# Interaction and MLP tower of a recommendation model: three chunks of pairs in layer 1 in place of four, the last tile's products in two passes, dense features loaded transposed

**Profile.** The page is one execution under the profiler, slowest core; times in us unless marked ns, Lnnn a source line. Parts: engine busy times, 40 slices in busy tenths (PEclk is TensorE's granted clock), DMA queues, the critical chain, the costliest instruction groups (busy, mean ns, idle before and its releaser), DMA issues.

```text
span 109.3 us, 2670 instructions
## 1 busy us (share of the span) xinstructions
PE 103.0 (94%) x1058; PEld 89.7 (82%) x1058; DVE 72.3 (66%) x150; ACT 62.2 (57%) x144; POOL 66.8 (61%) x74
## 2 busy tenths in 40 slices
PE   4999999999999999999999999959999999979992
PEld 4757787888888887999988989939998999869980
DVE  5689999999999999993299497002990321960011
ACT  4393144998992964847296694512994044962030
POOL 3777777777877777777777777777777600021000
PEclk9999999999999999999999999999999999999999
DMA  0799999665375899222121222211222100001000
GB/s 24 241 264 274 276 255 259 187 195 172 94 224 139 205 365 343 75 53 62 53 57 48 73 67 58 65 50 48 66 59 68 48 24 6 0 0 28 0 0 1
DMA packets 8103, 12.36 MB, mean 113 GB/s; under 512 B 2354, under 2 KB 3788, under 8 KB 8091
## 3 DMA queue, kind: packets, MB, share of 16 engines
q1 hardware_dynamic: 5978, 7.98, 25.9%
q0 software_dynamic: 2112, 4.22, 15.1%
HBM read 11.98 MB, written 0.00 MB: 110 GB/s over the span
## 4 chain that ended last, share of the span: by engine, by line
POOL 38%; PE 29%; issue 12%; DVE 9%; DMA 7%; SPq 2%; ACT 0%
POOL rows L254 38%; PE ps L664 8%; PE ps_g L635 6%; DVE gram L293 6%; PE ps L684 5%; PE ps_t L664 4%; DMA gram<-side 3%; PE ps_t L609 2%; DVE side L295 2%; DMA rows<-tbl,ids_sb 2%; SPq L198 2%; PE ps_g L684 2%; DMA ids_sb<-ids 2%; PE ps L697 1%; PE ps L534 1%
## 5 line engine op out<-in xcount | busy, mean ns | idle before, releaser
L254 POOL DMA_INDIRECT rows<-tbl,ids_sb x64 | 64.7, 1011 | 20.7 <-issue 19.2
L315 DVE TENSOR_SCALAR masks<-pick_ids,row_no 125x1024 fp32r<-125x1024 f32 x42 | 29.7, 764 | 0.1
L293 DVE COPY gram<-ps_g 26x64 f32<-26x64 f32 x64 | 13.9, 217 | 16.7 <-PE ps_g L635 15.7
L566 PE MATMUL ps_g<-masks,table_hi 125*128 125x512 f32 x56 | 22.3, 399 | 0.0
L568 PE MATMUL ps_g<-masks,table_lo 125*128 125x512 f32 x56 | 21.9, 391 | 0.0
L293 ACT COPY gram<-ps_g 26x64 f32<-26x64 f32 x64 | 13.5, 210 | 9.5 <-PE ps_g L635 8.6
L402 ACT CAST table_hi<-table 125x1024 fp32r<-125x1024 f32 (+1 forms) x11 | 11.2, 1018 | 12.1 <-DMA table<-tbl 7.0
L423 ACT COPY xt<-ps_t 128x512 f32<-128x512 f32 (+1 forms) x12 | 13.3, 1105 | 5.3 <-PE ps_t L609 5.3
L635 PE MATMUL ps_g<-xt 128*64 128x54 f32 x512 | 16.0, 223 | 0.2 <-DVE side L295 0.2
L635 PEld LDWEIGHTS ps_g<-xt 128*64 128x64 f32 x512 | 15.4, 138 | 0.9 <-issue 0.4
L664 PE MATMUL ps<-gram,w_sb 128*128 128x128 f32 x96 | 12.8, 279 | 1.3 <-DMA gram<-side 1.3
(11 more groups left out here) (63 smaller groups left out, 122.3 us busy)
## 6 DMA issues: line engine op xcount, KB each, us to landing
table<-tbl SPq DMA_DIRECT2D x20, 224.0 KB
rows<-tbl,ids_sb POOLq DMA_INDIRECT x64, 3.7
w_sb<-w_pairs SPq DMA_DIRECT2D x1, 1024.0 KB, 8.6
table<-tbl SPq DMA_DIRECT2D x20, 26.0 KB
h<-w_dense SPq DMA_DIRECT2D x1, 512.0 KB, 4.9
w_sb<-w SPq DMA_DIRECT2D x1, 512.0 KB, 9.6
dense_sb<-dense SPq DMA_DIRECT2D x1, 256.0 KB, 6.2
table<-tbl SPq DMA_DIRECT2D x2, 112.0 KB
```

The costliest lines, as they stand in the source:

```text
L254: pool.indirect_dma_start(out=rows[:, g % RING, f - a, :], out_offset=None, in_=tables[f], in_offset=bass.IndirectOffsetOnAxis(ap=ids_sb[: ...
L293: copy(gram[Q * q:Q * q + NF - 1, t % 2, :, of_part].rearrange("p c (a s) -> p c a s", a=2), block_j[:, G0 + q::NQ])
L315: dve.tensor_scalar(masks[:, w % MASKS], pick_ids[:, 2 * k:2 * k + 2], row_no[:, w:w + 1], None, ALU.is_equal).then_inc(masks_ready, 1)
L566: pe.matmul(ps, table_hi[:, u % SPLIT_SLOTS, i, c - first], masks[:, w % MASKS, i], start=(c == 0), stop=False)
```

**Starting point.**

| what | value |
|---|---|
| time, median of 3 runs | 111.18 us (111.10 to 111.28) |
| the profiled execution's own time | 111.12 us |
| its span in the profile | 109.3 us |
| granted TensorE clock, whole span | 1.0 of full speed |
| TensorE matmul busy | 103.0 us (94%) |
| TensorE weight load busy | 89.7 us (82%) |
| VectorE busy | 72.3 us (66%) |
| ScalarE busy | 62.2 us (57%) |
| GpSimd busy | 66.8 us (61%) |
| bytes moved by DMA | 12.36 MB, mean 113 GB/s |

**Computes.**

```
e = stack([tbl_i[ids[:, i]] for i in range(26)], axis=1)      # 512 x 26 x 128, fp32
combined = concatenate([dense[:, None, :], e], axis=1)        # 512 x 27 x 128
interactions = einsum('bfd,bgd->bfg', combined, combined)
iu0, iu1 = triu_indices(27, k=1)                              # 351 pairs of features
z = concatenate([dense, interactions[:, iu0, iu1]], axis=1)
h = concatenate([z, dense], axis=1)                           # 512 x 607
h = maximum(h @ W_top1 + b_top1, 0)                           # 607 x 512
h = maximum(h @ W_top2 + b_top2, 0)                           # 512 x 256
y = h @ W_top3                                                # 256 x 1
```

**Patch.**

- Layer 1 has three chunks of pairs in place of four, a layout with other places in `gram` for the pairs: 14 features' rows go through `side` in place of 10, with five DMAs for each tile (before, four), all issued by SyncE (before, GpSimd issued two of the last tile's). Layer 1 waits for all of them before its first chunk of pairs.
- The features are ordered with the picked ones ahead of the gathered ones. The last tile's products come in two passes: the first multiplies the first 19 features with one another, one sample to a matmul; the second multiplies all features with the last eight, two samples to a matmul. The spread of the second pass copies only the columns of those eight.
- The dense features are loaded transposed, straight into `dense_t`; their four transposes on TensorE and four of ScalarE's five copies of them are gone, and the load stands behind the fourth unit of table rows, not the second. The id rows are cleared to 128 partitions.
- TensorE's order is another, with the warming matmuls between the layers left out; the orders of VectorE and ScalarE follow it.

The diff, cut to its core:

```diff
@@ -13,34 +13,44 @@
 P = 128
 Q = 32
 NQ = P // Q
-PAIR_CHUNKS = 4
+PAIR_CHUNKS = 3
 NPICK = 10
 HALF = 4
 RAW = 4
 SPLIT_SLOTS = 3
 MASKS = 7
 RING = 6
+LATE_FIELDS = 8
 WARM = 4
 
 
 def pair_layout(nf):
 
 
+
+
     first = nf - PAIR_CHUNKS * NQ
-    moved = first - 1
-    spare = Q - moved
-
-    assert moved <= NQ * (PAIR_CHUNKS - 1) and first + NQ * (PAIR_CHUNKS - 1) - 1 <= spare and nf < Q
-    return first, moved, spare
-
-
-def moved_slot(m):
-
-    return (m - 1) % (PAIR_CHUNKS - 1), (m - 1) // (PAIR_CHUNKS - 1)
-
-
-def dlrm_tower(nc, dense, ids, picked_ids, tables, picked, w1_pairs, w1_dense, w2, b2, w3, out):
-    B, D = dense.shape
+    own = [first + PAIR_CHUNKS * (q + 1) - 1 for q in range(NQ)]
+    moved = [first - PAIR_CHUNKS * (q + 1) for q in range(NQ)]
+    at = [Q - (moved[q] + PAIR_CHUNKS - 1) for q in range(NQ)]
+    two_at = own[0] - 1
+    assert moved[-1] == 3 and all(own[q] <= at[q] for q in range(NQ)) and two_at + 2 <= at[0] and own[-1] < at[-1]
+    return first, own, moved, at, two_at
+
+
+def slot_of(f, g, nf):
+
+    first, own, moved, at, two_at = pair_layout(nf)
+    if g >= first:
+        return (g - first) % PAIR_CHUNKS, (g - first) // PAIR_CHUNKS, f
+    if g <= 2:
+        return g - 1, 0, two_at + f
+    q = (first - 1 - g) // PAIR_CHUNKS
+    return g - moved[q], q, at[q] + f
+
+
+def dlrm_tower(nc, dense_by_dim, ids, picked_ids, tables, picked, w1_pairs, w1_dense, w2, b2, w3, out):
+    D, B = dense_by_dim.shape
     NT = len(tables)
     NP = len(picked)
     NF = 1 + NT + NP
...
@@ -62,6 +73,12 @@
             cuts.insert(-1, NT - TG // 2)
         GROUPS += [(t, a, b) for a, b in zip(cuts, cuts[1:])]
 
+
+    LATE = NF - LATE_FIELDS
+    LAST_GROUP = [max(g for g, group in enumerate(GROUPS) if group[0] == t) for t in range(TILES)]
+    PASSES = [(t, 0, NF, NF - 1, LAST_GROUP[t]) for t in range(TILES - 1)]
+    EARLY_GROUP = next(g for g, (t, a, b) in enumerate(GROUPS) if t == TILES - 1 and 1 + NP + b == LATE)
+    PASSES += [(TILES - 1, 0, LATE, LATE, EARLY_GROUP), (TILES - 1, LATE, NF, NF - 1, LAST_GROUP[-1])]
     PARTS = 2
     PART = Q // PARTS
     PAIRS = NP // 2
...
@@ -186,17 +196,6 @@
 
             k, first, end = UNITS[u]
             return FIRST_CHUNK[k] + end
-
-        def move_short(eng, t, quadrants, signal):
-
-            eng.wait_ge(gram_dve, 2 * PARTS * (t + 1))
-            eng.wait_ge(gram_act, 2 * PARTS * (t + 1))
-            for q in quadrants:
-                m = 1 + q * (PC - 1)
-                n = min(PC - 1, MOVED + 1 - m)
-                assert moved_slot(m) == (0, q)
-                eng.dma_start(gram[Q * q + SPARE:Q * (q + 1), t % 2, 0:n].rearrange("p c b -> p (c b)"),
-                              side[:, t % 2, m - 1:m - 1 + n].rearrange("p c b -> p (c b)")).then_inc(signal, 16)
 
         @block.sync
         def _(sp):
...
@@ -217,16 +216,27 @@
 
             load_unit(0)
             load_unit(1)
-            sp.dma_start(dense_sb[:], dense.rearrange("(t p) d -> p t d", p=P)).then_inc(dense_in, 16)
             for u in range(2, len(UNITS)):
                 load_unit(u)
+                if u == 3:
+                    sp.dma_start(dense_t[:], dense_by_dim.rearrange("d (t b) -> d t b", t=TILES)).then_inc(dense_in, 16)
             sp.dma_start(wd_parts, w1_dense.rearrange("a p n -> p a n")).then_inc(wd_in, 16)
             sp.dma_start(w1_sb[:], w1_pairs.rearrange("(c p) n -> p c n", p=P)).then_inc(w1_in, 16)
             sp.dma_start(w2_sb[:], w2.rearrange("(c p) n -> p c n", p=P)).then_inc(w2_in, 16)
             sp.dma_start(b2_sb[:], b2).then_inc(small_in, 16)
             sp.dma_start(w3_sb[:], w3).then_inc(small_in, 16)
             for t in range(TILES):
-                move_short(sp, t, SP_MOVES[t], short_in[t % 2])
+
+                sp.wait_ge(gram_dve, 2 * PARTS * (t + 1))
+                sp.wait_ge(gram_act, 2 * PARTS * (t + 1))
+                for q in range(NQ):
+                    m = MOVED_FROM[q]
+                    rows_of = Q - MOVED_AT[q]
+                    sp.dma_start(gram[Q * q + MOVED_AT[q]:Q * (q + 1), t % 2].rearrange("p c b -> p (c b)"),
+                                 side[0:rows_of, t % 2, m - 1:m - 1 + PC].rearrange("p c b -> p (c b)")
+                                 ).then_inc(short_in[t % 2], 16)
+                sp.dma_start(gram[TWO_AT:TWO_AT + 2, t % 2, 0:2].rearrange("p c b -> p (c b)"),
+                             side[0:2, t % 2, 0:2].rearrange("p c b -> p (c b)")).then_inc(short_in[t % 2], 16)
 
             sp.wait_ge(y_ready, TILES)
             sp.dma_start(out.rearrange("b o -> o b"), y_sb[:]).then_inc(stored, 16)
...
@@ -244,20 +254,18 @@
             pool.affine_select(out=ident[:], in_=ident[:], compare_op=ALU.not_equal, fill=1.0, base=0,
                                pattern=[[-1, P]], channel_multiplier=1).then_inc(ident_ready, 1)
             pool.wait_ge(ident_ready, 1)
-            pool.tensor_copy(which[:], ident[0:NP, 0:NP]).then_inc(which_ready, 1)
+            pool.tensor_copy(which[:], ident[:, 0:NP]).then_inc(which_ready, 1)
             pool.wait_ge(ids_in, 16)
             for g, (t, a, b) in enumerate(GROUPS):
 
                 if g >= RING:
-                    pool.wait_ge(transposed, 1 + g - RING + 1)
+                    pool.wait_ge(transposed, g - RING + 1)
                 for f in range(a, b):
                     pool.indirect_dma_start(
                         out=rows[:, g % RING, f - a, :], out_offset=None, in_=tables[f],
                         in_offset=bass.IndirectOffsetOnAxis(ap=ids_sb[:, t, f:f + 1], axis=0),
                     ).then_inc(gathered[g], 16)
 
-            move_short(pool, TILES - 1, POOL_MOVES, short_in_pool)
-
         def ps_h1(t, n):
             if t < TILES - 1:
                 return ps_1[:, n]
...
@@ -280,28 +288,37 @@
         def ps_two(part, h, s):
 
             bank, col = divmod(s, PART // 2)
-            return ps_g[2 * Q * h:2 * Q * (h + 1), 1 - part, bank, col * 2 * NF:(col + 1) * 2 * NF]
-
-        def spread(copy, t, part, j, signal):
-
+            return ps_g[2 * Q * h:2 * Q * (h + 1), 1 - part, bank, col * 2 * NF:(col + 1) * 2 * NF].rearrange(
+                "p (s g) -> p s g", g=NF)
+
+        def spread(copy, n, part, j, signal):
+
+            t, lo, hi, rows_of, group = PASSES[n]
             h, one = divmod(j, 2)
             s0 = 2 * Q * h + 2 * PART * part + one
             of_part = slice(s0, s0 + 2 * PART - one, 2)
-            block_j = ps_g[Q * j:Q * j + NF - 1, 1 - part, :, 0:PART * NF].rearrange(
+            block_j = ps_g[Q * j:Q * j + rows_of, 1 - part, :, 0:PART * NF].rearrange(
                 "p a (s h g) -> p a s h g", h=2, g=NF)[:, :, :, one].rearrange("p a s g -> p g a s")
             for q in range(NQ):
-                copy(gram[Q * q:Q * q + NF - 1, t % 2, :, of_part].rearrange("p c (a s) -> p c a s", a=2),
-                     block_j[:, G0 + q::NQ])
-            last = copy(side[:, t % 2, :, of_part].rearrange("p m (a s) -> p m a s", a=2),
-                        block_j[0:MOVED, 1:1 + MOVED])
+                g = G0 + PC * q
+                a, b = max(g, lo), min(g + PC, hi)
+                own = min(OWN[q], rows_of)
+                if a < b:
+                    last = copy(gram[Q * q:Q * q + own, t % 2, a - g:b - g, of_part].rearrange(
+                        "p c (a s) -> p c a s", a=2), block_j[0:own, a:b])
+            if lo == 0:
+                last = copy(side[:, t % 2, :, of_part].rearrange("p m (a s) -> p m a s", a=2),
+                            block_j[0:MOVED, 1:1 + MOVED])
             last.then_inc(signal, 1)
 
         @block.vector
         def _(dve):
             dve.memset(ident[:], 0.0).then_inc(zeroed, 1)
+            dve.memset(id_rows_r[:].bitcast(F32), 0.0).then_inc(id_rows_cleared, 1)
+            dve.wait_ge(id_rows_cleared, 1)
             dve.memset(xt[:, 0:TILES // 2, :, NF:Q], 0.0).then_inc(pads_ready, 1)
             dve.wait_ge(id_rows_in, 16)
-            dve.tensor_copy(id_rows_r[:], id_rows).then_inc(id_rows_ready, 1)
+            dve.tensor_copy(id_rows_r[0:NP], id_rows).then_inc(id_rows_ready, 1)
             dve.memset(xt[:, TILES // 2:TILES, :, NF:Q], 0.0).then_inc(pads_ready, 1)
 
             def keep_ids(n):
...
@@ -357,13 +374,13 @@
             dve.wait_ge(wd_in, 16)
             dve.tensor_tensor(wd_sb[:], wd_parts[:, 0], wd_parts[:, 1], ALU.add).then_inc(wd_ready, 1)
 
-            def spread_part(t, part):
-                dve.wait_ge(gram_done, PARTS * t + part + 1)
-
-                if t >= 2 and part == 0:
-                    dve.wait_ge(h1_done, t - 1)
+            def spread_part(n, part):
+                dve.wait_ge(gram_done, PARTS * n + part + 1)
+
+                if n in (2, 3) and part == 0:
+                    dve.wait_ge(h1_done, n - 1)
                 for j in (0, 1):
-                    spread(dve.tensor_copy, t, part, j, gram_dve)
+                    spread(dve.tensor_copy, n, part, j, gram_dve)
 
```

(178 more changed lines are left out.)

**Estimate beforehand.** The prediction took GpSimd's unbroken gathers and, behind them, a nearly saturated TensorE as the bounds. It summed 6.0 us added less 6.8 us removed, -0.8 us, to forecast 110.4 us, range 107.9 to 112.2.

**After the run.** The kernel now needs 2.7% less time.

| | before | after |
|---|---|---|
| time, median | 111.23 us (4 runs, 111.10 to 111.28) | 108.19 us (4 runs, 108.06 to 108.45) |
| ratio | | 0.9731 (0.9710 to 0.9752) |
| the profiled execution's own time | 111.12 us | 108.45 us |
| its span | 109.3 us | 106.6 us |
| granted TensorE clock | 1.0 | 1.0 |

The account below looks back on a forecast made before the run.

Parts of the forecast that it names:

- 6.8 us removed: TensorE, turn 14 to layer 3 of tile 2: chunks, layer 2 of tile 0, warming matmuls, spread wait and side-row move go.
- the early pass as 6 us on the path: Last tile's first pass on TensorE: 256 records add 7.9 us at 30.8 ns, 3.9 if half as dear; about 6 taken.
- the gathers as a bound: GpSimd issues gathers without a break; the last starts at 86.19 us and is the same gather after the change.
- a chunk of tile 2 and layer 2 of tile 0: TensorE from turn 14: a layer 1 chunk, 0.89 us, removed; layer 2, 1.8 us, moves ahead of turn 14.
- the time around the move of the rows from `side`: Last tile: time lost around the move of its side rows goes; no separate size given, counted within 6.8 us.
- Warming matmuls, counted as 1.3 us removed: TensorE between turn 14 and layer 3 of tile 2: the warming matmuls go, twice 0.67 us.
- the wait for the spread would go: Last tile: TensorE's 0.8 us wait for its spread goes, since that spread shrinks from five copies to three.
- the price of the second pass: Last tile's late pass on TensorE: still costs about 3.9 us.
- strongest other side: Early pass: records cost their full 30.8 ns, 7.9 us outweigh 6.8, kernel takes about 112.3 us; chance of slower 0.34.
- Dense features loaded transposed, forecast as hidden: Earlier on TensorE: the transposed dense load frees 0.44 us of transposes, hidden behind the gathers.

**Why the direction was right and the size was not.**

The prediction summed TensorE's work from the 14th of the 17 groups of gathered rows that it transposes (turn 14) to layer 3 of tile 2: 6.8 us removed, an early pass (the last tile's first pass, over 19 features) of 6.0 us added, 0.8 us gained. Measured were 3.0 us, 111.23 to 108.19 us.

**Main cause of the gain: the tail behind the last gather.** Splitting the last tile's products takes the spread of 19 features and the moved rows out of it. In the kernel before, the last tile's products start at 90.22 and the span ends 19.1 us later; after the change those of the second pass start at 91.02 and 15.6 us remain. With one pass for the last tile, all else of the change kept and TensorE kept at work and at full clock, the kernel took 110.62 us (0.9968 of before, against 0.9731) and the same stretch was 19.1 us again. So 2.6 of the 3.0 us go without the two passes; the three chunks, the missing warming matmuls and the transposed dense load leave 0.4 us without them, because TensorE then waits for the spread and the moved rows. But the gain needs the shorter layer 1 as well: with the two passes kept and a fourth chunk of zeros put back into every tile, the kernel took 110.45 us (0.9964), again only 0.4 us less than before. With two passes the path to the end is TensorE's own work, and there each chunk left out counts; with one it is a chain of waits, and there it does not. The 3.0 us can't be shared out between the two.

**The step that failed: the early pass as 6 us on the path.** The term was wrong twice. The pass holds TensorE for 4.5 us, 1.24 for the second half of its 256 records (9.7 ns each) and 3.26 for the first (25 ns each), where the prediction took 6.0 us, 23 ns each: an estimate of its author's between 3.9 and 7.9 us, which no row and no run shows. And of those 4.5 us only 1.1 reach the end (0.4 to 1.8 by the interval): with nearly all of its matmuls left out the kernel took 106.96 us (0.9632), against 108.19 (0.9731). GpSimd's last gather starts at 85.8 us with the pass and at 86.0 without it, its rows land about 2.5 us later, and without the pass TensorE waited 2.7 us for gathered rows between 78 and 89 us, where with it it waited for none. The prediction named the gathers as a bound and then left them out of its sum.

**The other term, 6.8 us removed, was too large for the same reason.** Without the early pass's matmuls the changed kernel takes 0.9632 of the time before, 4.1 us less and not 6.8. Of the 6.8 us, 2.7 stood ahead of the last tile's products (a chunk of tile 2 and layer 2 of tile 0): there that run gained 0.4 us (the products start at 89.80 in place of 90.22), the rest met the gathers. The other 4.1, behind their start, gave 3.6 (15.5 us in place of 19.1). The sizes that the prediction names come to 5.7 us; the last 1.1, for the time around the move of the rows from `side`, had no row. The sum as measured is 4.1 less 1.1, 3.0 us. Two errors of one sign in a difference partly cancel, 2.7 us against 4.9; so it is in part luck that the direction was right and that 108.19 us lies within the range given.

**Warming matmuls, counted as 1.3 us removed.** These stood between the layers of the last tiles, their result not used. Leaving them out of the kernel before gave 0.9967 (0.9929 to 1.0006): no change that is clear, and TensorE's wait for the last spread grew from 0.8 to 1.7 us instead. In that kernel they stood for the most part in a wait, and were worth 0.8 us at most by themselves. That the wait for the spread would go was right: it is not among TensorE's waits after. So was the price of the second pass, 3.9 us forecast: its 128 records took 1.98, 1.04 and 1.04 us.

**The prediction's strongest other side, 30.8 ns a record whatever its size and 112.3 us, did not come.** What is true of it is seen in the first part of the early pass: 3.26 us for 128 records, 25 ns each over all, with gaps that no engine or transfer ends. With the pass's matmuls issued twice the kernel took 115.94 us, 7.9 us more, where 256 records at 9.7 ns are 2.5 us. A long run of such small matmuls is thus bounded by something other than their work, and by what is open. One candidate is the supply of instructions. Each record is a matmul and a weight load in the trace: the doubled pass's trace has 256 more of each, 3,607 instructions in place of 3,095. On instruction queue q8 its page counts 12 packets, 0.20 MB, where that of the changed kernel counts 10, 0.16 MB. Two packets more for 512 instructions more would be 256 instructions, or 128 records, to a packet of 16 KB. Four such packets moved between 84.4 and 95.4 us, some 3.6 us apart; with 128 records in 3.6 us that gives, as an estimate from these counts, 28 ns a record, near the 25 measured. But the profile does not say for which engine the packets are, none moved at the end of the two longest gaps (86.9 and 94.2 us; the packets came at 84.5, 88.1, 91.8 and 95.3), and no run changed the supply. From 92.0 to 94.2 no engine and no DMA was at work, so contention with them does not explain that gap either. The second part of the early pass shows how quick such records can be: 9.7 ns each, 19 ns for an fp32 matmul of two records, with 19 weight columns and results on four groups of output partitions in turn.

**Dense features loaded transposed, forecast as hidden.** TensorE's first products start at 51.48 in the trace after and at 51.72 before. Since the chain after is unbroken from there on by way of the first spread, the moved rows and TensorE, those 0.24 us may count; this part was not run alone and stays open.

**What to carry to other kernels.**

Before summing what is added to a saturated engine, take the removed work out first and ask what it would then wait for: here the wait for the gathers would have taken up three quarters of the added pass. When a tail is a chain of product, copy, move and layer behind the last data to arrive, compute all that doesn't need that data ahead of it, even at the price of more matmuls: against the form with one pass, the last products start 1.4 us later here and the stretch behind that start is 3.5 us shorter. What is then left in the tail is work, and only then does leaving work out of it pay. But keep runs of very small matmuls short: the same pass issued twice cost 7.9 us more.

**What the runs showed of the hardware that was not expected.**

- fp32 products with 64 weight columns take 31 to 32 ns a record whether 54 or 16 columns are streamed (128 in 3.94 us, 64 in 2.04 us); with 19 weight columns and 19 streamed, 9.7 ns. So the streamed columns do not set the price of the first kind; whether the fewer weight columns or the results' four groups of output partitions, used in turn (two with 64 weight columns), make the small ones cheaper was not separated.
- With the early pass's matmuls issued twice, 256 such small records in a row ran at 25 ns each, with gaps of up to 1.2 us in mid-stream, and one of 2.2 us in the next part.
- With 0.22 us of TensorE work in two, its granted clock fell to half for part of the next 4 us (0.57 and 0.58 on average), and two chunks of layer 1 took 3.38 us where they take 1.79 at a granted clock of 1.0; this was with one pass for the last tile. In the changed kernel the early pass fills that stretch, and the clock stays at 1.0. In the run that kept only 4 of the pass's 64 matmuls in each part there were 0.33 us of work in the same two, and it stayed at 1.0 too, so it does not fall in every such pause.
